# The last 42 value and 42 gate channels of a feed-forward share one block of 128 weight columns, with the order lists made anew

## The chip, the cores and the metric

One core of a Trainium2 chip runs the kernel in one launch. The metric is the device time of a run in microseconds; three runs of the kernel before took 845.84, 847.56 and 847.74 us, the median is 847.56 us. A profiled execution, with a trace of every instruction, took 846.65 us.

## The reference, cut to what matters

Eight samples of 256 tokens with 256 channels first go through a cross attention with 16 heads. Its result, normalised, goes through two layers of windowed attention (8 heads of 64) and a gated feed-forward with HID = 682 hidden channels. The feed-forward is what the change is about:

```python
HID = int(DIM * 4 * 2 / 3)                    # 682 = 5 * 128 + 42
h = (h - mu) / jnp.sqrt(var + 1e-05) * lg + lb
h = h @ w1 + b1                               # 256 -> 2 * 682
a, g = jnp.split(h, 2, axis=-1)
h = a * jax.nn.gelu(g, approximate=False)
x = x + h @ w2 + b2                           # 682 -> 256
```

## The kernel before, in words

**Two parts.** `cross_attention` does the eight samples and leaves the normalised result in DRAM. `layers` then does JOBS = 16 jobs (8 samples in layer 0, then the same 8 in layer 1); job j works on the 256 tokens of one sample. Both parts are software pipelines written for five queues: the matrix engine (PE), ACT, DVE, POOL, and SP, which issues most DMAs.

**What sets the order.** In `layers` each queue has a list: `PE_ORDER`, `ACT_ORDER`, `DVE_ORDER`, `POOL_ORDER`, `SP_ORDER`. An entry `(stage, ahead, g)` says that in turn k of the pipeline piece g of that stage is done for job k + ahead; `jobs(order)` walks the list once for each k. Each queue runs its own list strictly in order and waits on semaphores for what it needs, so the lists decide what stands behind what. There is no scheduler at run time.

**Precision.** Each product of two fp32 matrices is done as three matmuls: high part by high part, high by low, low by high (`products`). So each operand has a `hi` tile (ACT copies it) and a `lo` tile (DVE or POOL subtracts).

**The stages of PE for one job**, with the line of each: `turn_y` and `turn_h` (transpositions of 4 tiles, L1031), `project` (six pieces of 6 matmuls of 512 columns, L1050), `turn_qk` (four pieces, L1062), `scores` (four pieces, L1075), `turn_probs` (eight pieces of 3 transpositions, L1084), `values` (four pieces, L1097), `output` (two pieces, L1109), `hidden` (six pieces, L1126) and `down` (six pieces of 6 matmuls, L1137).

**The feed-forward.** `hidden` piece g makes 128 value channels in columns 0 to 255 of a PSUM bank and 128 gate channels in columns 256 to 511: 6 matmuls of 256 columns for each half, 12 in all. The last piece, g = 5, has only 42 channels of each kind, and takes the same 12 matmuls; the rest of its 128 weight columns is computed and not read:

```python
for a in range(2):
    for e, (w, x) in enumerate(products):
        for d in range(KD):
            c = a * HID + g * P
```

Behind it stand, for each piece: `gelu` on ACT (L1206, reads the gates), `gate_up` on DVE (L1368, multiplies with the values and frees the bank), `high_u` on ACT (L1213), `low_u` on POOL (L1262), and then `down` on PE. For g = 5 these four work on 42 partitions. `hidden` piece 0 waits for `low_z` on DVE (L1363), a subtraction with two operands in SBUF.

**Other stages that the prediction names.** On DVE: `rotate` (L1292 to L1297), `add_k` (L1306), `floor` (L1302), `scale_z` (L1358), `invert` (L1327), `stats` with a small copy (L1341 to L1347), `norm` (L1352). On POOL: `power` (L1232), `scale_k` (L1241), `add_q` (L1236), `divide` (L1247), `root` (L1251 to L1253). On SP: `shift`, five DMAs that move the block's result by one token and on which `stats` waits.

**Weights.** `fetch` brings a piece of one layer's weights from DRAM into a landing tile that lies on the `lo` tile itself, `take_high` copies the high part on ACT (L168), `take_low` subtracts in place on POOL (L176). Layer 1's pieces are fetched and split while job 7 and job 8 run: k, q, v, then wo, w1 and w2. Layer 1's w1 can be fetched only when job 7's last `hidden` is done, and job 8's first `hidden` waits for `take_low` of it.

**Banks.** Six PSUM banks go round among the stages of PE in the order of `PE_ORDER`; a piece waits until the reader of the piece before it in its bank is done.

## Time and profile before

| | value |
|---|---|
| median of 3 runs | 847.56 us |
| lowest, highest | 845.84, 847.74 us |
| profiled execution | 846.65 us |
| its span, first to last instruction | 844.9 us |
| PE busy | 772.4 us, 91% |
| DVE, ACT, POOL busy | 74%, 68%, 63% |
| granted clock of PE, mean over the span | 0.977 |
| chain that ended last, share of PE | 58% |

The span is what the trace shows; 1.75 us of the profiled execution lie around it. The cross attention fills about the first 215 us, then the 16 jobs follow. Start times are in us from the span's start. A row of the timeline joins instructions of one line and form that follow each other. In a row of PE the length of a matmul includes the part of it that overlaps its successor, so the pace is read from the starts of the rows and not from their lengths.

### The profile page before, as it was taken

Reading aid. Unit: us, or ns where it says so; the run is one execution under the profiler, and the core shown is the slowest. Engines: PE = TensorE matmul, PEld = TensorE weight load, DVE = VectorE, ACT = ScalarE, POOL = GpSimd, SP = SyncE. Lnnn points to the kernel's source line nnn. Section 1 sums busy time; section 2 is a strip of 40 time slices with the busy share of each in tenths; the row PEclk is TensorE's granted clock in tenths of the full one; section 3 lists DMA queues with packets and bytes.
Section 4 is the critical chain, followed back from the end, with each engine's and each line's share of the span. In section 5 each row is a group of like instructions: output and inputs, shape, how many; then the busy total and the mean of one; then the engine's idle time right before and its main releaser. Section 6 shows DMA issues by size and latency. Waiting matters only on the chain.

```text
span 844.9 us, 19786 instructions
## 1 busy us (share of the span) xinstructions
PE 772.4 (91%) x7152; PEld 674.1 (80%) x7152; DVE 625.5 (74%) x1742; ACT 572.5 (68%) x1400; POOL 528.8 (63%) x691
## 2 busy tenths in 40 slices
...
DMA packets 46304, 37.85 MB, mean 45 GB/s; under 512 B 11596, under 2 KB 44032, under 8 KB 46080
## 3 DMA queue, kind: packets, MB, share of 16 engines
...
## 4 chain that ended last, share of the span: by engine, by line
PE 58%; DVE 5%; ACT 4%; POOL 3%; issue 2%; SPq 1%; DMA 1%; POOLq 0%; DVEq 0%; ACTq 0%
PE l_ps L1126 15%; PE l_ps L1050 14%; PE l_ps L1137 6%; PE l_ps L1109 6%; PE l_ps L1097 5%; PE l_ps L1075 5%; PE l_ps L1084 4%; PE l_ps L1062 3%; PE l_ps L1031 1%; ACT l_probs L1187 1%; DVE l_probs L1322 1%; POOL r_w1lo L176 1%; ACT L1206 1%; DMA l_h<-l_zero_row 1%; DVE l_ssq L1284 1%
## 5 line engine op out<-in xcount | busy, mean ns | idle before, releaser
L1247 POOL TENSOR_TENSOR l_probs<-l_probs,l_share 128x128 f32<-128x128 f32 (+1 forms) x256 | 124.5, 516 | 81.8 <-DVE l_share L1327 81.8
L1187 ACT ACTIVATE l_probs<-l_probs,l_nm 128x128 f32<-128x128 f32 (+1 forms) x256 | 113.5, 445 | 23.0 <-DVE l_nm L1322 22.8
L1232 POOL TENSOR_TENSOR l_rnorm<-l_ssq,l_mhalf 128x8 f32<-128x8 f32 x64 | 104.4, 1638 | 37.1 <-DVE l_ssq L1302 36.8
L1322 DVE CUSTOM_DVE_ANT_0 l_probs<-l_ps,r_mask,l_rnorm 128x128 f32<-128x128 f32 (+1 forms) x256 | 93.0, 410 | 5.7 <-PE l_ps L1075 4.0
L1262 POOL TENSOR_TENSOR l_ulo<-l_uf,l_uhi 128x256 fp32r<-128x256 f32 x96 | 71.4, 745 | 26.6 <-ACT l_uhi L1213 26.3
L764 DVE TENSOR_REDUCE x_nm<-x_ps 128x2 f32<-128x512 f32 x128 | 79.9, 684 | 10.8 <-PE x_ps L508 9.4
L1126 PE MATMUL l_ps<-l_zThi,r_w1hi 128*128 128x256 f32 x384 | 83.7, 299 | 4.6 <-issue 4.3
L1193 ACT ACTIVATE l_probsT<-l_ps 128x384 f32<-128x384 f32 x128 | 58.3, 485 | 40.6 <-PE l_ps L1084 40.6
L1126 PE MATMUL l_ps<-l_zTlo,r_w1hi 128*128 128x256 f32 x384 | 76.9, 282 | 0.0
L1126 PE MATMUL l_ps<-l_zThi,r_w1lo 128*128 128x256 f32 x384 | 76.7, 281 | 0.0
L627 ACT ACTIVATE x_probs<-x_ps 128x512 f32<-128x512 f32 x128 | 66.1, 607 | 9.7 <-PE x_ps L535 8.8
L1050 PE MATMUL l_ps<-r_wqkvhi,l_yThi 128*128 128x512 f32 x192 | 64.3, 416 | 3.3 <-DVE l_uf L1368 1.6
L1126 PEld LDWEIGHTS l_ps<-l_zThi,r_w1hi 128*128 128x128 f32 x384 | 58.4, 188 | 9.9 <-issue 7.4
L1084 PE MATMUL l_ps<-r_ident,l_probs 128*128 128x128 f32 x384 | 63.0, 274 | 3.2 <-POOL l_probs L1247 2.7
L1050 PE MATMUL l_ps<-r_wqkvlo,l_yThi 128*128 128x512 f32 x192 | 61.1, 400 | 0.0
L1050 PE MATMUL l_ps<-r_wqkvhi,l_yTlo 128*128 128x512 f32 x192 | 60.9, 398 | 0.0
L1368 DVE SCALAR_TENSOR_TENSOR l_uf<-l_ps,r_b,l_gate 128x256 f32<-128x256 f32 x96 | 45.2, 471 | 20.6 <-ACT l_gate L1206 19.0
L1156 ACT ACTIVATE l_sq<-l_ps 128x512 f32<-128x512 f32 x64 | 37.9, 592 | 32.9 <-PE l_ps L1050 32.8
L1137 PE MATMUL l_ps<-r_w2hi,l_uhi 128*128 128x256 f32 x192 | 58.4, 304 | 1.2 <-POOL r_w2lo L176 1.1
L1126 PEld LDWEIGHTS l_ps<-l_zTlo,r_w1hi 128*128 128x128 f32 x384 | 59.4, 189 | 0.0
L1126 PEld LDWEIGHTS l_ps<-l_zThi,r_w1lo 128*128 128x128 f32 x384 | 59.0, 189 | 0.0
L1137 PE MATMUL l_ps<-r_w2hi,l_ulo 128*128 128x256 f32 x192 | 54.4, 283 | 0.0
(161 smaller groups left out, 2403.4 us busy)
## 6 DMA issues: line engine op xcount, KB each, us to landing
...
```

The costliest lines, as they stand in the source:

```text
L627: act.activation(probs[:, h % X_SLOTS, :], bank("scores", s, h)[:, :], ACT.Exp, scale=XD ** -0.5).then_inc(probs_ready.sem, 1)
L764: dve.tensor_reduce(nm[:, b, :, h], bank("max", s, h)[:, :].rearrange("p (t k) -> p t k", t=T), AX_X, ALU.max, negate=True).then_inc(max_r ...
L1050: mm = pe.matmul(bank("project", j, g)[:, :], yT[x][:, b, at:at + P], wqkv[w][:, d, COLUMNS[c] * INNER:(COLUMNS[c] + 1) * INNER], start=(e ...
L1084: mm = pe.transpose(bank("turn_probs", j, g)[:, i * P:(i + 1) * P], probs[:, g, i * P:(i + 1) * P], ident[:, :])
L1126: mm = pe.matmul(bank("hidden", j, g)[:, a * N:(a + 1) * N], w1[w][:, d, c:c + P], zT[x][:, b, d], start=(e == 0 and d == 0), stop=(e == 2 ...
L1137: mm = pe.matmul(bank("down", j, 0)[:, t * D:(t + 1) * D], u[x][:, g, t * P:(t + 1) * P], w2[w][:, g, :], start=(e == 0 and g == 0 and t = ...
L1187: last = act.activation(probs[:, g, at], probs[:, g, at], ACT.Exp, scale=-1.0, bias=nm[:, b, g, t:t + 1], accum_out=total[:, b, g, t:t + 1])
L1193: act.activation(probsT[:, g % SLOTS, :], bank("turn_probs", j, g)[:, 0:PAIRS_OF_TILES * P], ACT.Copy).then_inc(probsT_ready.sem, 1)
L1232: pool.tensor_tensor(rnorm[:, b, t, c], ssq[:, b, t, c], mhalf[:, :], ALU.pow).then_inc(norm_ready.sem, 1)
L1247: last = pool.tensor_tensor(p, p, share[:, b, g, t:t + 1].to_broadcast([P, (t + 1) * P]), ALU.mult)
L1262: pool.tensor_tensor(u[1][0:r, g], uf[0:r, g % 2], u[0][0:r, g].bitcast(F32), ALU.subtract).then_inc(u_lo.sem, 1)
L1322: last = dve.tensor_tensor_reduce(probs[:, g, at], bank("scores", j, g)[:, at], mask[:, at], rnorm[:, b, t, 1, g:g + 1], BIGGEST, ALU.add, ...
```

## The change

It does three things.

- **One block for the last channels.** The 42 value channels and the 42 gate channels of `hidden` piece 5 lie in one block of 128 weight columns, values from column 0, gates from column 64. The piece becomes 6 matmuls, which write one half of the bank; the values land in partitions 0 to 41, the gates in partitions 64 to 105. `gelu` and the biases of this piece work on partitions 64 to 105; `gate_up` reads the values at partition 0 and the gates at partition 64 and writes at partition 0.
- **w1 is fetched in four DMAs**, not one, to put the columns in this order: two of 640 columns and two of 42 (168 bytes in a row), and is split by two instructions in each of `take_high` and `take_low`, not one.
- **All five lists are new.** Every queue does the same stages; the lists begin at another point of the turn, and inside the turn some stages stand at other places.

The diff, with the lists cut to their first lines:

```diff
--- before.py
+++ after.py
@@ -47,6 +47,9 @@
 HID = int(D * 4 * 2 / 3)
 J = -(-HID // P)
 HID_LAST = HID - (J - 1) * P
+WHOLE = (J - 1) * P
+HALF = P // 2
+LAST = slice(HALF, HALF + HID_LAST)
 VW = 32
 MASKED = 1e30
 BIGGEST = 3e38
@@ -127,10 +130,10 @@
 
     wqkv = weights("wqkv", [P, KD, 3 * INNER])
     wo = weights("wo", [P, HP, D])
-    w1 = weights("w1", [P, KD, 2 * HID + P - HID_LAST])
+    w1 = weights("w1", [P, KD, 2 * WHOLE + P])
     w2 = weights("w2", [P, J, D])
     y_in = [Count(sem(f"y_in{b}"), [(j,) for j in range(JOBS) if j % 2 == b], 16) for b in range(2)]
-    weights_in = {piece: Count(sem("in_" + piece), [(l,) for l in range(LAYERS)], 32 if piece == "w2" else 16) for piece in PIECES}
+    weights_in = {piece: Count(sem("in_" + piece), [(l,) for l in range(LAYERS)], {"w1": 64, "w2": 32}.get(piece, 16)) for piece in PIECES}
     high, low = [{piece: Count(sem(name + piece), [(l,) for l in range(LAYERS)]) for piece in PIECES} for name in ("high_", "low_")]
     return Kept(ident, yn, table, b1, b2, ln, mask, wqkv, wo, w1, w2, sem("ident_in"), y_in, sem("table_ready"), sem("small_in"),
                 weights_in, high, low)
@@ -144,7 +147,7 @@
     if piece == "wo":
         return [[w[:, :, :]] for w in kept.wo]
     if piece == "w1":
-        return [[w[:, :, 0:2 * HID]] for w in kept.w1]
+        return [[w[:, :, 0:2 * WHOLE + HID_LAST], w[:, :, 2 * WHOLE + HALF:2 * WHOLE + HALF + HID_LAST]] for w in kept.w1]
     return [[w[:, 0:J - 1], w[0:HID_LAST, J - 1]] for w in kept.w2]
 
 
@@ -153,8 +156,17 @@
     if piece in "kqv":
         c = COLUMNS["kqv".index(piece)]
         sources = [io["wqkv"][l].rearrange("(k p) n -> p k n", p=P)[:, :, c * INNER:(c + 1) * INNER]]
-    elif piece in ("wo", "w1"):
+    elif piece == "wo":
         sources = [io[piece][l].rearrange("(k p) n -> p k n", p=P)]
+    elif piece == "w1":
+
+        source, landing = io["w1"][l].rearrange("(k p) n -> p k n", p=P), kept.w1[2]
+        for c in range(2):
+            engine.dma_start(landing[:, :, c * WHOLE:(c + 1) * WHOLE],
+                             source[:, :, c * HID:c * HID + WHOLE]).then_inc(kept.weights_in["w1"].sem, 16)
+            engine.dma_start(landing[:, :, 2 * WHOLE + c * HALF:2 * WHOLE + c * HALF + HID_LAST],
+                             source[:, :, c * HID + WHOLE:(c + 1) * HID]).then_inc(kept.weights_in["w1"].sem, 16)
+        return
     else:
         sources = [io["w2"][l, 0:(J - 1) * P].rearrange("(k p) n -> p k n", p=P), io["w2"][l, (J - 1) * P:HID]]
     for to, source in zip(parts_of(kept, piece)[2], sources):
@@ -195,7 +207,7 @@
             m = (J - 1) * P
             sp.dma_start(kept.b1[:, l, c, 0:J - 1], src[0:m].rearrange("(j p) -> p j", p=P),
                          allow_slow_non_contiguous=True).then_inc(done, 16)
-            sp.dma_start(kept.b1[0:HID_LAST, l, c, J - 1:J], src[m:HID].rearrange("(p j) -> p j", j=1),
+            sp.dma_start(kept.b1[LAST, l, c, J - 1:J], src[m:HID].rearrange("(p j) -> p j", j=1),
                          allow_slow_non_contiguous=True).then_inc(done, 16)
         sp.dma_start(kept.b2[:, l], io["b2"][l].partition_broadcast(P)).then_inc(done, 16)
         for c, name in enumerate(("ln_g", "ln_b")):
@@ -647,7 +659,7 @@
             pool.memset(va[:, :, :, :, XD:XD + 1], 1.0).then_inc(set_up, 1)
             for i in range(2):
                 pool.memset(kept.w2[i][:, J - 1].bitcast(F32), 0.0).then_inc(padded, 1)
-                pool.memset(kept.w1[i][:, :, 2 * HID:].bitcast(F32), 0.0).then_inc(padded, 1)
+                pool.memset(kept.w1[i][:, :, 2 * WHOLE + HID_LAST:].bitcast(F32), 0.0).then_inc(padded, 1)
 
             def root(s, i):
                 b = s % 2
@@ -793,41 +805,42 @@
 
 
 
-    PE_ORDER = [("project", 3, 0), ("project", 3, 1), ("project", 3, 2), ("turn_probs", 2, 4), ("turn_h", 1, 0),
...
-    ACT_ORDER = [("new_high", 0, 2), ("exp", 0, 4), ("gelu", -2, 4), ("high_y", 1, 0), ("copy_turned", 0, 0),
...
-    DVE_ORDER = [("max", 2, 1), ("add_y", 1, 0), ("max", 2, 2), ("invert", 2, 0), ("max", 2, 3), ("invert", 2, 1),
...
-    POOL_ORDER = [("divide", 2, 0), ("divide", 2, 1), ("new_low", -1, 5), ("new_low", 2, 0), ("divide", 2, 2),
...
-    SP_ORDER = [("shift", 0, 0), ("store_y", -1, 0), ("fetch_w2", -1, 0), ("store_out", -2, 0), ("fetch_wo", 1, 0),
...
+    PE_ORDER = [("hidden", 0, 5), ("turn_y", 3, 0), ("down", 0, 0), ("turn_probs", 2, 0), ("down", 0, 1), ("down", 0, 2),
...
+    ACT_ORDER = [("high_u", 1, 1), ("high_qk", 3, 1), ("gelu", 1, 2), ("high_o", 2, 1), ("new_high", 3, 1),
...
+    DVE_ORDER = [("invert", -1, 2), ("max", -1, 5), ("max", -1, 6), ("stats", -2, 0), ("low_y", 0, 0), ("gate_up", -3, 4),
...
+    POOL_ORDER = [("power", 2, 0), ("power", 2, 1), ("new_low", -1, 4), ("add_q", 2, 0), ("divide", 1, 7), ("power", 2, 2),
...
+    SP_ORDER = [("shift", 1, 0), ("fetch_w2", 0, 0), ("store_out", -1, 0), ("load_x1", 0, 0), ("store_y", 0, 0),
...
 
     def jobs(order):
 
@@ -1119,10 +1132,10 @@
                             pe.wait_ge(*kept.low["w1"].of(l))
                         pe.wait_ge(*z_lo.of(j, 0))
                     wait_emptied(pe, "hidden", j, g)
-                    for a in range(2):
+                    for a in range(2 if g < J - 1 else 1):
                         for e, (w, x) in enumerate(products):
                             for d in range(KD):
-                                c = a * HID + g * P
+                                c = a * WHOLE + g * P if g < J - 1 else 2 * WHOLE
                                 mm = pe.matmul(bank("hidden", j, g)[:, a * N:(a + 1) * N], w1[w][:, d, c:c + P], zT[x][:, b, d],
                                                start=(e == 0 and d == 0), stop=(e == 2 and d == KD - 1))
                     mm.then_inc(fills("hidden", j, g), 1)
@@ -1200,11 +1213,11 @@
                     act.wait_ge(*z_ready.of(j, 0))
                     act.activation(zT[0][:, b], z[:, :, :], ACT.Copy).then_inc(z_hi.sem, 1)
                 if stage == "gelu":
-                    r = P if g < J - 1 else HID_LAST
+                    rows, at = (slice(0, P), slice(N, 2 * N)) if g < J - 1 else (LAST, slice(0, N))
                     act.wait_ge(*full("hidden", j, g))
                     wait_for(act, uf_ready.of(j, g - 2) if g >= 2 else uf_ready.of(j - 1, g + J - 2))
-                    act.activation(gate[0:r, g % 2], bank("hidden", j, g)[0:r, N:2 * N], ACT.Gelu,
-                                   bias=b1[0:r, l, 1, g:g + 1]).then_inc(gate_ready.sem, 1)
+                    act.activation(gate[rows, g % 2], bank("hidden", j, g)[rows, at], ACT.Gelu,
+                                   bias=b1[rows, l, 1, g:g + 1]).then_inc(gate_ready.sem, 1)
                 if stage == "high_u":
                     r = P if g < J - 1 else HID_LAST
                     if j >= 1:
@@ -1362,11 +1375,11 @@
                     dve.wait_ge(*z_hi.of(j, 0))
                     dve.tensor_tensor(zT[1][:, b], z[:, :, :], zT[0][:, b].bitcast(F32), ALU.subtract).then_inc(z_lo.sem, 1)
                 if stage == "gate_up":
-                    r = P if g < J - 1 else HID_LAST
+                    r, rows = (P, slice(0, P)) if g < J - 1 else (HID_LAST, LAST)
                     dve.wait_ge(*gate_ready.of(j, g))
                     wait_for(dve, u_lo.of(j, g - 2) if g >= 2 else u_lo.of(j - 1, g + J - 2))
-                    dve.scalar_tensor_tensor(uf[0:r, g % 2], bank("hidden", j, g)[0:r, 0:N], b1[0:r, l, 0, g:g + 1],
-                                             gate[0:r, g % 2], ALU.add, ALU.mult).then_inc(uf_ready.sem, 1)
+                    dve.scalar_tensor_tensor(uf[0:r, g % 2], bank("hidden", j, g)[0:r, 0:N], b1[rows, l, 0, g:g + 1],
+                                             gate[rows, g % 2], ALU.add, ALU.mult).then_inc(uf_ready.sem, 1)
                 if stage == "add_down":
                     dve.wait_ge(*full("down", j, 0))
                     dve.wait_ge(*y1b_ready.of(j, 0))
```

**Where the lists move instructions.** PE, from the `turn_probs` piece ahead of `hidden` piece 5 to the first rows of `down`, before (L1126 is `hidden`, L1084 `turn_probs`, L1031 `turn_y`, L1137 `down`):

```order
L1084 MATMUL l_ps<-r_ident,l_probs 128x128 x3
L1126 MATMUL l_ps<-l_zThi,r_w1hi 128x256 x2
L1126 MATMUL l_ps<-l_zTlo,r_w1hi 128x256 x2
L1126 MATMUL l_ps<-l_zThi,r_w1lo 128x256 x2
L1126 MATMUL l_ps<-l_zThi,r_w1hi 128x256 x2
L1126 MATMUL l_ps<-l_zTlo,r_w1hi 128x256 x2
L1126 MATMUL l_ps<-l_zThi,r_w1lo 128x256 x2
L1031 MATMUL l_ps<-r_ident,r_yn 128x128 x4
L1084 MATMUL l_ps<-r_ident,l_probs 128x128 x3
L1137 MATMUL l_ps<-r_w2hi,l_uhi 128x256
```

The same place now, from the last rows of `hidden` piece 4 on; the lines are 13 higher:

```order
L1139 MATMUL l_ps<-l_zTlo,r_w1hi 128x256 x2
L1139 MATMUL l_ps<-l_zThi,r_w1lo 128x256 x2
L1139 MATMUL l_ps<-l_zThi,r_w1hi 128x256 x2
L1139 MATMUL l_ps<-l_zTlo,r_w1hi 128x256 x2
L1139 MATMUL l_ps<-l_zThi,r_w1lo 128x256 x2
L1044 MATMUL l_ps<-r_ident,r_yn 128x128 x4
L1150 MATMUL l_ps<-r_w2hi,l_uhi 128x256
L1150 MATMUL l_ps<-r_w2lo,l_uhi 128x256
L1150 MATMUL l_ps<-r_w2hi,l_ulo 128x256
L1150 MATMUL l_ps<-r_w2hi,l_uhi 128x256
```

Piece 5 has lost three of its six rows and stands right behind piece 4, `turn_probs` 0 and 1 stand behind the first and the fourth `down`.

DVE, from the end of `rotate` 1 to what stands behind `low_z`, before (L1306 is `add_k`, L1358 `scale_z`, L1330 `low_o`, L1363 `low_z`, L1284 the sum of squares):

```order
L1297 TENSOR_TENSOR l_rot<-l_ps,r_table 128x8x32
L1306 TENSOR_TENSOR l_rot<-l_rot 128x512
L1358 TENSOR_SCALAR l_z<-l_ps,r_ln 128x256 x2
L1327 RECIPROCAL l_share<-l_total 128x2
L1330 TENSOR_TENSOR l_klo<-l_ps,l_khi 128x512
L1363 TENSOR_TENSOR l_zTlo<-l_z,l_zThi 128x512
L1284 TENSOR_REDUCE l_ssq<-l_sq 128x8
```

and now:

```order
L1310 TENSOR_TENSOR l_rot<-l_ps,r_table 128x8x32
L1371 TENSOR_SCALAR l_z<-l_ps,r_ln 128x256 x2
L1319 TENSOR_TENSOR l_rot<-l_rot 128x512
L1376 TENSOR_TENSOR l_zTlo<-l_z,l_zThi 128x512
L1297 TENSOR_REDUCE l_ssq<-l_sq 128x8
L1340 RECIPROCAL l_share<-l_total 128x2
L1315 TENSOR_TENSOR l_ssq<-l_ssq,l_floor 128x8
```

`scale_z` has moved ahead of `add_k`, and `invert` 7 and `low_o` 0 behind `low_z`.

POOL at the change of layer, from the first two `power` of job 9 on, before (L1241 is `scale_k`, L1236 `add_q`, L1247 `divide`, L176 `take_low`):

```order
L1232 TENSOR_TENSOR l_rnorm<-l_ssq,l_mhalf 128x8 x2
L1241 TENSOR_TENSOR l_rot<-l_rot,l_rnorm 128x512
L176 TENSOR_TENSOR r_w1lo<-r_w_landing,r_w1hi 128x2x1364
L1236 TENSOR_TENSOR l_rot<-l_rot 128x512
L1247 TENSOR_TENSOR l_probs<-l_probs,l_share 128x128
L1247 TENSOR_TENSOR l_probs<-l_probs,l_share 128x256
L1232 TENSOR_TENSOR l_rnorm<-l_ssq,l_mhalf 128x8
L1236 TENSOR_TENSOR l_rot<-l_rot 128x512
L1241 TENSOR_TENSOR l_rot<-l_rot,l_rnorm 128x512
```

and now:

```order
L1245 TENSOR_TENSOR l_rnorm<-l_ssq,l_mhalf 128x8 x2
L188 TENSOR_TENSOR r_w1lo<-r_w_landing,r_w1hi 128x2x1322
L188 TENSOR_TENSOR r_w1lo<-r_w_landing,r_w1hi 128x2x42
L1249 TENSOR_TENSOR l_rot<-l_rot 128x512
L1260 TENSOR_TENSOR l_probs<-l_probs,l_share 128x128
L1260 TENSOR_TENSOR l_probs<-l_probs,l_share 128x256
L1245 TENSOR_TENSOR l_rnorm<-l_ssq,l_mhalf 128x8
L1254 TENSOR_TENSOR l_rot<-l_rot,l_rnorm 128x512
L1249 TENSOR_TENSOR l_rot<-l_rot 128x512
L1254 TENSOR_TENSOR l_rot<-l_rot,l_rnorm 128x512
```

`take_low` of w1 is two instructions and stands ahead of the first `scale_k`, which has moved behind the third `power`. The turns without weights are the same without those rows.

POOL, a little later, around `take_low` of layer 1's w2, before:

```order
L1262 TENSOR_TENSOR l_ulo<-l_uf,l_uhi 128x256
L1247 TENSOR_TENSOR l_probs<-l_probs,l_share 128x128
L1247 TENSOR_TENSOR l_probs<-l_probs,l_share 128x256
L1247 TENSOR_TENSOR l_probs<-l_probs,l_share 128x128
L1247 TENSOR_TENSOR l_probs<-l_probs,l_share 128x256
L176 TENSOR_TENSOR r_w2lo<-r_w_landing,r_w2hi 128x1280
L176 TENSOR_TENSOR r_w2lo<-r_w_landing,r_w2hi 42x256
L1247 TENSOR_TENSOR l_probs<-l_probs,l_share 128x128
L1247 TENSOR_TENSOR l_probs<-l_probs,l_share 128x256
```

and now:

```order
L1245 TENSOR_TENSOR l_rnorm<-l_ssq,l_mhalf 128x8
L1275 TENSOR_TENSOR l_ulo<-l_uf,l_uhi 128x256
L188 TENSOR_TENSOR r_w2lo<-r_w_landing,r_w2hi 128x1280
L188 TENSOR_TENSOR r_w2lo<-r_w_landing,r_w2hi 42x256
L1260 TENSOR_TENSOR l_probs<-l_probs,l_share 128x128
L1260 TENSOR_TENSOR l_probs<-l_probs,l_share 128x256
L1275 TENSOR_TENSOR l_ulo<-l_uf,l_uhi 128x256
L1260 TENSOR_TENSOR l_probs<-l_probs,l_share 128x128
```

It has moved from behind two `divide` pieces to ahead of the first.

Beside these places: of the pieces of `project`, `hidden` and `down` in a turn of PE, nine stood behind a transposition or `values`, and eleven do now (`down` 0, 1, 5, `project` 0, 3, 4, 5, `hidden` 0, 1, 2, 3). The two pairs of `values` stood behind `turn_probs`, and stand behind `down` 5 and `hidden` 2 now; `turn_qk` 0 stands behind `values` 3 and `scores` 0 behind `turn_qk` 3. On POOL, `take_low` of layer 1's q and v stand together behind `divide` 3, where they stood apart.

## Rows read from the trace of the kernel before

**Rows 1.** The page, busy time and share of the span, each engine.
```profile
PE 772.4 (91%) x7152; PEld 674.1 (80%) x7152; DVE 625.5 (74%) x1742; ACT 572.5 (68%) x1400; POOL 528.8 (63%) x691
```

**Rows 2.** Window of one job: length; busy PE, PEld, DVE, ACT, POOL; clock, DMA share, GB/s.
```profile
412.92:448.98 36.06, 36.06 (x298) 32.58 (x297) 28.87 (x88) 27.53 (x73) 25.15 (x35) 1.00 0.08 24
```

**Rows 3.** The chain that ended last: start, length; each job's output product (L1109).
```profile
448.98 3.02 PE l_ps L1109 x24
...
485.10 3.02 PE l_ps L1109 x24
...
523.74 3.02 PE l_ps L1109 x24
...
560.04 3.02 PE l_ps L1109 x24
...
602.22 3.02 PE l_ps L1109 x24
...
639.80 3.02 PE l_ps L1109 x24
```

**Rows 4.** Timeline of PE, two steady jobs: start, length, [idle before it and its releaser].
```profile
438.45 0.48 PE L1126 MATMUL l_ps<-l_zThi,r_w1hi 128*128 128x256 f32 x2
...
455.72 0.49 PE L1084 MATMUL l_ps<-r_ident,l_probs 128*128 128x128 f32 x3
455.96 0.49 PE L1126 MATMUL l_ps<-l_zThi,r_w1hi 128*128 128x256 f32 x2
456.29 0.40 PE L1126 MATMUL l_ps<-l_zTlo,r_w1hi 128*128 128x256 f32 x2
...
457.48 0.60 PE L1031 MATMUL l_ps<-r_ident,r_yn 128*128 128x128 f32 x4
...
476.06 0.49 PE L1084 MATMUL l_ps<-r_ident,l_probs 128*128 128x128 f32 x3
476.48 1.52 PE L1097 MATMUL l_ps<-l_probsT,l_v 128*64 128x256 f32 x16
```

**Rows 5.** Timeline of PE: the idle stretches between the first and the last job.
```profile
501.77 0.71 PE L1050 MATMUL l_ps<-r_wqkvhi,l_yThi 128*128 128x512 f32 x2 [1.64 <-DVE l_uf L1368]
...
590.11 0.47 PE L1126 MATMUL l_ps<-l_zThi,r_w1hi 128*128 128x256 f32 x2 [4.31 <-issue]
...
612.76 0.39 PE L1137 MATMUL l_ps<-r_w2hi,l_uhi 128*128 128x256 f32 x1 [1.12 <-POOL r_w2lo L176]
...
823.38 1.12 PE L1031 MATMUL l_ps<-r_ident,l_h 128*128 128x128 f32 x4 [4.77 <-DVE l_h L1352]
```

**Rows 6.** Timeline of POOL, a steady job and the change of layer.
```profile
417.93 3.77 POOL L1247 TENSOR_TENSOR l_probs<-l_probs,l_share 128x128 f32<-128x128 f32 x8 [3.85 <-DVE l_share L1327]
...
429.95 3.23 POOL L1232 TENSOR_TENSOR l_rnorm<-l_ssq,l_mhalf 128x8 f32<-128x8 f32 x2
433.15 1.04 POOL L1241 TENSOR_TENSOR l_rot<-l_rot,l_rnorm 128x512 f32<-128x512 f32 x1
...
581.27 6.04 POOL L176 TENSOR_TENSOR r_w1lo<-r_w_landing,r_w1hi 128x2728 fp32r<-128x2728 f32 x1
...
609.09 3.62 POOL L176 TENSOR_TENSOR r_w2lo<-r_w_landing,r_w2hi 128x1280 fp32r<-128x1280 f32 x2
```

**Rows 7.** Timeline of DVE, the same two places.
```profile
432.05 0.68 DVE L1306 TENSOR_TENSOR l_rot<-l_rot 128x512 f32<-128x512 f32 x1
...
435.02 1.90 DVE L1363 TENSOR_TENSOR l_zTlo<-l_z,l_zThi 128x512 fp32r<-128x512 f32 x1 [0.72 <-ACT l_zThi L1201]
...
582.13 7.88 DVE L1363 TENSOR_TENSOR l_zTlo<-l_z,l_zThi 128x512 fp32r<-128x512 f32 x1 [0.72 <-ACT l_zThi L1201]
```

**Rows 8.** Timeline of ACT and its DMA queue, second layer's w1.
```profile
569.42 0.37 ACTq L161 DMA_DIRECT2D r_w_landing<-in_w  x1
...
577.31 2.48 ACT L168 ACTIVATE r_w1hi<-r_w_landing 128x2728 fp32r<-128x2728 f32 x1
```

**Rows 9.** DMA issues: KB each, median us from issue to landing.
```profile
r_w_landing<-in_w ACTq DMA_DIRECT2D x1, 1364.0 KB, 5.7
```

61 lines of the change are left out of this document (31 added, 30 removed).

## The prediction

> **What bounds the kernel now.** I read the page first, and its busy times. PE is busy for 91% of the span and DVE, the next, for 74% [rows 1]. That is a mean over two parts of the program, so the window of one steady job of the second part comes next: PE is busy for all of its 36.06 us, at a granted clock of 1.00 (2.4 GHz), while DVE is busy for 28.9, ACT for 27.5 and POOL for 25.2 [rows 2]. The reader is to see that one engine is full and the others have 7 us or more to spare in each job. The chain of waits says the same in another way: it stays on PE, and the `output` piece of one job follows that of the job before by 36.12, 38.64, 36.30, 42.18 and 37.58 us [rows 3]. So a job costs 36.1 us of PE, and three jobs, those that split layer 1's weights, cost more: 2.5 us (q, k, v), 6.1 us (w1) and 1.5 us (w2).
>
> A full PE could hide short waits, since a matmul's recorded length reaches into its successor. The starts of the rows decide that: in `hidden` piece 5 the second pair of matmuls starts 0.33 us behind the first, and from there five pairs take 457.48 − 456.29 = 1.19 us, 0.238 each [rows 4]. That is an even pace of 0.119 us for one matmul, with no wait in it. The first pair is 0.09 us slower, and stands behind a transposition. PE is the bound, and its price for a matmul of 256 columns is 0.119 us.
>
> **The change part by part.**
>
> *Six matmuls fewer in each job.* 6 × 0.119 = 0.71 us of PE. In steady jobs nothing else covers PE's time, so it is gained in full. One job is an exception: at the end PE stands still for 4.77 us ahead of the last `turn_h` [rows 5], since the chain from the last `output` through SP's five DMAs to `norm` is longer than the PE work beside it. `hidden` 5 of job 14 lies beside that chain; what it saves lengthens the wait. So 15 of 16 count: −10.7 us.
>
> *What stands behind what on PE.* A piece behind a transposition or behind `values` pays about 0.09 us at its first pair [rows 4]. Eleven such pieces instead of nine: +0.18 us for each job. Against that, `values` started 0.42 us behind a `turn_probs` piece [rows 4], where three transpositions take 0.24 (the start of `hidden` behind `turn_probs` in the same rows), so each pair of `values` paid 0.17; now both stand behind matmuls. The trace shows no such neighbours, nor `turn_qk` behind `values`, nor `scores` behind `turn_qk`. Bounds: nothing for the `values` and nothing for the two others gives 0.18 − 0.34 = −0.16 us for a job; 0.17 for every one gives 0.18 + 0.34 = +0.52. I take +0.10, nearer the lower end, since most neighbours that the rows show cost 0.09 or less. Over 16 jobs: +1.6 us (−2.6 to +8.3).
>
> *Layer 1's w1.* `take_low` holds POOL for 6.04 us [rows 6], and DVE's `low_z`, issued in it, ends only after 7.88 us where it takes 1.90 in a steady job [rows 7]; `hidden` 0 of job 8 waits for it, and PE stands still for 4.31 us [rows 5]. This stays. The two instructions cover 2644 + 84 columns instead of 2728, so the work is the same and one more instruction starts. For its price, w2's pair took 3.62 us [rows 6] where 1280 columns at the pace of w1 would take 2.83: an upper bound of 0.8 us for the second instruction, with 0.2 as the lower one (84 of 2728 columns). On ACT the second one costs at most as much. `scale_k`, 1 us, no longer stands ahead of `take_low`; and the fetch is issued right behind `gelu` 5, not behind a table load and other work. The fetch itself: it took 5.7 us to land [rows 9], and ACT began to split it 577.31 − 569.42 = 7.9 us after its issue [rows 8]. Three more DMAs at 0.37 us of ACT's queue each [rows 8], and 512 rows of 168 bytes, may use up these 2.2 us; ACT's list leaves about as much between issue and `take_high` as before. I take −0.5 us for the place (−1.5 to +2).
>
> Short rows have a rule: "DMA: Bandwidth & Descriptors" of the Trainium skill (Specifications) puts the shortest transfer at full rate at 512 bytes, with a read, a change and a write back below it. No row here shows w1 in 168-byte rows; if these 512 rows cost what 512-byte rows cost, they would be 0.26 MB beside 1.4 MB, an estimate of about 1 us more by that page, which is inside the slack above.
>
> *Layer 1's w2.* Its `take_low`, 3.62 us, made PE wait 1.12 us [rows 6, 5]. Now it stands ahead of `divide` 0, where POOL is idle for 3.85 us in a steady job [rows 6]: it fits, if w2 has landed. −1.1 us (−1.5 to +2, the latter if the landing is late and ACT waits between two `high_qk`).
>
> *Layer 1's q, k, v.* PE waited 1.64 us for a bank whose reader is `gate_up` of `hidden` 5 [rows 5], which stands on DVE behind `stats`, while POOL does a `take_low`. Now q and v stand together behind `divide` 3, and it is `norm` that they can hold up. I expect the stall to move and not to go: 0 (−2.5, all of it gone, to +3, twice of it).
>
> *The rest.* w1's four DMAs in the first part are issued by SP, some 1.1 us later in all, with PE work of that part beside them: 0; if that cover is gone, 1.1. `gelu` and `gate_up` of piece 5 keep their size and only change partitions; DVE has 7 us of room in a job, so even twice their time is hidden. Fill and end of the pipeline do the same stages: 0 (±1).
>
> **Sum.** 846.65 − 10.7 + 1.6 − 0.5 − 1.1 = 835.95 us for the profiled execution. That execution lies 0.9 us under the median of the runs shown, so I forecast 836.9 us.
>
> **The rivals.**
>
> *Freed time becomes a wait.* The loops through ACT, DVE and POOL could be nearly as tight as PE, so that the new lists give back what the six matmuls save. For: `exp` 4 now stands behind `gelu` 5 and waits for a table load. Against: 7 us of room on DVE and 8.5 on ACT in each job [rows 2]. If all of the 10.7 us goes: 847.56 − 0.5 − 1.1, about 846; if half goes, 836.9 + 5.3 = 842.2.
>
> *`low_z` is held up in every job, and it gets slower.* The place is DVE's `low_z`, ahead of `hidden` 0. In job 8 it was held as long as POOL worked without a pause [rows 6, 7]; in a steady job too it took 1.90 us. There POOL has `add_q` and `divide` 7; now also the third `power` (3.23 / 2 = 1.6 us) and `scale_k` (1.04) stand behind these, instead of ahead or later [rows 6]. `low_z` ended at 436.92 [rows 7], and `hidden` 0 started at 438.45 [rows 4], 1.5 us later. Held for 1.6 + 1.0 = 2.7 us more than now, it makes PE lose 1.2 us in each job: 836.9 + 15 × 1.2 = 855 us. It is slower than before only from a hold of 1.5 + 0.7 = 2.2 us more than now. Against it: `divide` 7 waits for `invert` 7 and the third `power` for `floor` 2, both behind `low_z` on DVE now, so POOL must pause first.
>
> That such a hold exists is what "SBUF — State Buffer" of the Trainium skill (SBUF: two separate sides) states: DVE with two SBUF inputs and GpSimd share a pair of ports that the one who starts first keeps for its whole instruction. The trace agrees for `take_low` (7.88 us), but not for `power`: `add_k`, with two SBUF inputs, ran in 0.68 us at 432.05, in the middle of two `power` that filled POOL from 429.95 to 433.18 [rows 6, 7]. By the page, `add_k` would be held by `power` too; by the row it is not.
>
> *The change doesn't do what it says.* The six matmuls are gone from the built order; only PE's pace could differ, if the half bank cost more. Nothing in the rows speaks for it; it would fall into the first rival.
>
> **How the numbers follow.** The forecast has 0.78: 831 to 844 us. The low end takes the gain in full, the free side of the neighbours (−4.2 against my value) and some of the weight terms; the high end +6.7 from the neighbours at their worst, or half of the gain lost with a late landing. The first rival in full, 844 to 850, has 0.10; `low_z` and anything else that makes it slower 0.05; under 831 us 0.07. About 0.3% (2.5 us) is what a measurement of this kernel can tell from no change. Faster by more than that is under 845.0: 0.78 + 0.07 and a little of the first rival, 0.87. Within it 0.08, slower 0.05.
>
> **What would show it.** Right: `output` follows `output` by 35.3 to 35.6 us in steady jobs, PE has 96 matmuls fewer and stays full in those windows; `hidden` 5 takes 0.71 us; the wait ahead of the last `turn_h` is some 0.7 us longer; no wait for w2's `take_low`; a wait of about 4 us ahead of `hidden` 0 of job 8. Wrong: new idle time on PE in each steady job (the first rival, or `low_z` if it stands ahead of `hidden` 0); a steady period over 35.7 with no idle time means that I priced the neighbours wrongly; a longer stall at w1 with `take_high` waiting for the landing means that the short rows cost more than the slack.

## The result, and the profile after

The changed kernel takes **860.56 us** (median of 4 runs, 857.84 to 862.74), where the kernel before takes 846.7 us beside it. The ratio is 1.0162, with a 95% interval of 1.0127 to 1.0196: 13.9 us slower, where 836.9 us was forecast and 844 us was the top of the range.

First the windows of the changed kernel. The first two rows are one job each, from `output` to `output`; the third is a piece of the second (length; busy time of PE, PEld, DVE, ACT, POOL; clock, DMA share, GB/s):

```profile
689.57:725.71 36.14, 35.67 (x292) 31.92 (x291) 29.52 (x88) 28.21 (x73) 26.51 (x36) 1.00 0.11 31
725.71:764.89 39.18, 37.18 (x291) 33.00 (x291) 28.77 (x88) 28.50 (x73) 26.44 (x36) 0.96 0.10 28
739.28:743.96 4.68, 4.68 (x15) 3.75 (x16) 2.94 (x9) 3.53 (x12) 4.06 (x9) 0.64 0.00 0
```

A quiet job, one without a late DMA and without weights to split, takes 36.14 us with six matmuls fewer, no less than the 36.06 of before [rows 2], and PE is no longer full: 35.67 of 36.14 us. Some jobs take 39 us, and in them the full clock is not always granted (0.96 over the second job, 0.64 in the piece). What PE waits for, between 340 and 802 us (total, times, longest):

```profile
PE l_ps L1097 <- DVE l_nm L1335: 13.8, 10, 3.3
PE l_ps L1139 <- DVE l_rot L1310: 4.6, 2, 3.6
```

The first is `turn_probs` piece 2, which takes the PSUM bank of the last `scores` piece, and `max` 7 on DVE (L1335) is the reader that empties it. That was so before too. Why `max` 7 comes late is told by the chain that ended last, here through one job (start, length):

```profile
689.57 3.06 PE l_ps L1122 x24
...
692.73 0.70 DVE l_y L1348
...
693.44 0.36 SPq L1003
...
693.90 0.69 SPq L1010
...
696.30 0.58 SPq L1013
...
696.92 1.72 DMA l_h<-l_zero_row
698.66 0.77 DVE l_stats L1354 x2
...
700.26 0.47 DVE l_uf L1381
...
701.06 0.40 DVE l_probs L1335
...
701.61 0.52 PE l_ps L1097 x3
...
725.71 3.06 PE l_ps L1122 x24
```

`output`, then `add_y` on DVE, `load_y` and the five DMAs of `shift` on SP, the landing of the last of them, `stats`, `low_y`, `gate_up` 4, `max` 7, and `turn_probs` 2. That is 12.04 us from the start of `output`; PE's work from there to the next `output` is 725.71 − 701.61 = 24.10 us. The sum is the job's 36.14 us: a loop that closes once in each job, and `hidden` 5 is not in it, but beside its DMAs. DVE's timeline at that place, changed kernel:

```profile
697.25 0.08 DVE L1335 DVE_READ_ACCUMULATOR2_ANT l_nm<- 128x1 f32 x1
698.66 0.75 DVE L1354 BATCH_NORM_STATS2 l_stats<-l_h 128x6 f32<-128x256 f32 x2 [1.33 <-DMA l_h<-l_zero_row]
...
699.69 0.66 DVE L1293 TENSOR_TENSOR l_yTlo<-l_ps,l_yThi 128x512 fp32r<-128x512 f32 x1
700.26 0.47 DVE L1381 SCALAR_TENSOR_TENSOR l_uf<-l_ps,r_b,l_gate 128x256 f32<-128x256 f32 x1
...
700.98 0.48 DVE L1335 CUSTOM_DVE_ANT_0 l_probs<-l_ps,r_mask,l_rnorm 128x256 f32<-128x256 f32 x1
```

and in the kernel before (the last `max` ended at 457.46; the first row is SP's last issue of the shift):

```profile
456.32 0.58 SPq L1001 DMA_DIRECT2D l_h<-l_zero_row  x1
```

```profile
458.92 0.69 DVE L1280 TENSOR_TENSOR l_yTlo<-l_ps,l_yThi 128x512 fp32r<-128x512 f32 x1 [1.46 <-ACT l_yThi L1150]
459.53 0.15 DVE L1327 RECIPROCAL l_share<-l_total 128x2 f32<-128x2 f32 x1
459.60 0.46 DVE L1368 SCALAR_TENSOR_TENSOR l_uf<-l_ps,r_b,l_gate 128x256 f32<-128x256 f32 x1
459.98 0.74 DVE L1341 BATCH_NORM_STATS2 l_stats<-l_h 128x6 f32<-128x256 f32 x2
```

Before, the last DMA landed 1.64 us after its issue, at 457.96, and `stats` was reached at 459.98: 2.02 us of slack. Now `stats` stands ahead of `low_y`, `gate_up` 4 and `max` 7, and starts 0.02 us after the landing in each of the 16 jobs. All slack is gone, and everything on DVE behind `stats` hangs on a landing.

**A late landing now goes straight to PE.** In the job of 39.18 us the last DMA was issued at 733.07 and landed 3.24 us later, not 1.7. Packets by queue while that DMA was under way, in the job at 697 and then in the late one:

```profile
q1 hardware_dynamic: 116, 0.02, 6.4%
```

```profile
q1 hardware_dynamic: 381, 0.28, 25.5%
q8 instruction: 1, 0.02, 2.1%
```

The late one shares its time with a packet of 16 KB of the queue that fetches instructions. Most of the 0.28 MB beside it is `store_out` (256 KB), which SP issues 0.6 us behind the zeros in both jobs; the longer window takes in its start, so these rows alone don't tell one cause from the other. Then PE waited 1.99 us, and ran at half clock:

```profile
736.80 0.49 PE L1097 MATMUL l_ps<-r_ident,l_probs 128*128 128x128 f32 x3
739.28 0.52 PE L1097 MATMUL l_ps<-r_ident,l_probs 128*128 128x128 f32 x3 [1.99 <-DVE l_nm L1335]
739.55 0.84 PE L1063 MATMUL l_ps<-r_wqkvhi,l_yThi 128*128 128x512 f32 x2
740.20 1.05 PE L1063 MATMUL l_ps<-r_wqkvlo,l_yThi 128*128 128x512 f32 x2
741.05 1.05 PE L1063 MATMUL l_ps<-r_wqkvhi,l_yTlo 128*128 128x512 f32 x2
741.90 1.05 PE L1063 MATMUL l_ps<-r_wqkvhi,l_yThi 128*128 128x512 f32 x2
```

Two matmuls of 512 columns take 0.85 us here, which is 1.2 GHz; the first piece of `project` takes 741.90 − 739.55 = 2.35 us, where the next job's at full clock takes 1.47. The two slow pieces cost 1.6 us on top of the wait.

Where the time went, by job (the table below): from the first `output` to the last the changed kernel's trace is 19 us longer than that of before. The four jobs whose shift landed late (jobs 3, 8, 9 and 12, after 3.50, 4.25, 3.73 and 3.24 us) have 12 of them, job 8 with w1's own waits in it; the first two jobs have 2.9, the job of q, k, v and the one behind it 3.5. The first `output` came 2.6 us earlier than before, which takes some of it back.

### The profile page after: what moved, and what is told of

Read it like the earlier page. It is cut to its first block, busy times and chain, and to the rows that moved or that the text cites. A ratio compares the mean times of both kernels' runs of the same rounds, so it can differ in the third digit from the quotient of the medians.

```text
span 859.6 us, 19604 instructions
## 1 busy us (share of the span) xinstructions
PE 769.0 (89%) x7056; PEld 666.2 (78%) x7056; DVE 630.3 (73%) x1742; ACT 581.9 (68%) x1402; POOL 523.4 (61%) x693
## 4 chain that ended last, share of the span: by engine, by line
PE 47%; DVE 11%; SPq 5%; DMA 5%; issue 2%; ACT 2%; POOL 1%; POOLq 0%; DVEq 0%; ACTq 0%
PE l_ps L1063 14%; PE l_ps L1139 11%; PE l_ps L1122 5%; PE l_ps L1110 5%; PE l_ps L1097 4%; DMA l_h<-l_zero_row 3%; PE l_ps L1150 3%; PE l_ps L1075 3%; PE l_ps L1088 2%; SPq L1012 1%; DVE l_probs L1335 1%; DVE l_y L1348 1%; DVE l_stats L1354 1%; SPq L1011 1%; DMA r_yn<-y 1%
## 5 line engine op out<-in xcount | busy, mean ns | idle before, releaser
L1335 DVE CUSTOM_DVE_ANT_0 l_probs<-l_ps,r_mask,l_rnorm 128x128 f32<-128x128 f32 (+1 forms) x256 | 93.7, 409 | 5.2 <-PE l_ps L1088 3.5
L1139 PE MATMUL l_ps<-l_zThi,r_w1hi 128*128 128x256 f32 x352 | 78.2, 304 | 4.8 <-DVE l_rot L1310 4.8
L1097 PE MATMUL l_ps<-r_ident,l_probs 128*128 128x128 f32 x384 | 63.1, 276 | 15.6 <-DVE l_nm L1335 14.6
L1063 PE MATMUL l_ps<-r_wqkvhi,l_yThi 128*128 128x512 f32 x192 | 68.4, 438 | 5.5 <-DVE l_yTlo L1293 3.7
L1139 PE MATMUL l_ps<-l_zTlo,r_w1hi 128*128 128x256 f32 x352 | 71.5, 285 | 0.0
L1139 PE MATMUL l_ps<-l_zThi,r_w1lo 128*128 128x256 f32 x352 | 71.1, 284 | 0.0
L1097 PEld LDWEIGHTS l_ps<-r_ident,l_probs 128*128 128x128 f32 x384 | 45.8, 141 | 23.4 <-issue 17.2
L1063 PE MATMUL l_ps<-r_wqkvlo,l_yThi 128*128 128x512 f32 x192 | 63.0, 410 | 0.0
L1139 PEld LDWEIGHTS l_ps<-l_zThi,r_w1hi 128*128 128x128 f32 x352 | 54.6, 192 | 7.9 <-issue 5.8
L1139 PEld LDWEIGHTS l_ps<-l_zTlo,r_w1hi 128*128 128x128 f32 x352 | 55.0, 192 | 0.0
L1139 PEld LDWEIGHTS l_ps<-l_zThi,r_w1lo 128*128 128x128 f32 x352 | 54.9, 191 | 0.0
L1226 ACT ACTIVATE l_uhi<-l_uf 128x256 fp32r<-128x256 f32 x96 | 39.0, 412 | 23.4 <-DVE l_uf L1381 22.7
```

The source lines that it names most:

```text
L1063: mm = pe.matmul(bank("project", j, g)[:, :], yT[x][:, b, at:at + P], wqkv[w][:, d, COLUMNS[c] * INNER:(COLUMNS[c] + 1) * INNER], start=(e ...
L1097: mm = pe.transpose(bank("turn_probs", j, g)[:, i * P:(i + 1) * P], probs[:, g, i * P:(i + 1) * P], ident[:, :])
L1139: mm = pe.matmul(bank("hidden", j, g)[:, a * N:(a + 1) * N], w1[w][:, d, c:c + P], zT[x][:, b, d], start=(e == 0 and d == 0), stop=(e == 2 ...
L1335: last = dve.tensor_tensor_reduce(probs[:, g, at], bank("scores", j, g)[:, at], mask[:, at], rnorm[:, b, t, 1, g:g + 1], BIGGEST, ALU.add, ...
```

## The experiments

Theory A, formed from this profile: the new lists, not the block, cost the time, by a loop through the shift that has no slack left. (The loop turned out to be the larger part of that price and not all of it, see e5.) Theory B: the block of 128 columns costs. The kernel before is run beside each; ratios are to it, with 95% intervals.

| run | us | ratio (interval) |
|---|---|---|
| e1, new lists alone | 859.6 | 1.0131 (1.0100 to 1.0162) |
| e2, block alone | 838.75 | 0.9895 (0.9877 to 0.9913) |
| e3, change, `stats` later | 869.33 | 1.0269 (1.0246 to 1.0292) |
| e4, change, zeros first | 862.82 | 1.0167 (1.0141 to 1.0193) |
| e5, change, zeros ahead of `load_y` | 848.54 | 1.0014 (1.0000 to 1.0029) |
| e9, change, two DMAs more | 883.64 | 1.0436 (1.0411 to 1.0461) |
| e12, change, `max` 7 ahead of `stats` | 857.76 | 1.0115 (1.0095 to 1.0136) |
| e6, block alone, zeros ahead | 837.84 | 0.9893 (0.9872 to 0.9913) |
| e8, block alone, two DMAs more | 843.82 | 0.9958 (0.9940 to 0.9976) |
| e7, e6 with `gate_up` 5 ahead of `stats` | 841.88 | 0.9933 (0.9915 to 0.9952) |
| e10, e7 with w2 split earlier | 838.95 | 0.9898 (0.9877 to 0.9920) |
| e11, e6 with w2 split earlier | 838.16 | 0.9885 (0.9861 to 0.9908) |

**e1 and e2, the change taken apart.**

```diff
  e1: before.py with PE_ORDER, ACT_ORDER, DVE_ORDER, POOL_ORDER and SP_ORDER of after.py
  e2: after.py with the five lists of before.py
```

> The kernel before (12 matmuls in hidden piece 5, w1 in one DMA) with the five new lists. Theory A, the loop through the shift: with the new lists DVE stands in stats until SP's five shift DMAs have landed, and the max behind it frees the bank of turn_probs 2; the period of 36.08 us is that loop's (27.15 us of PE from turn_probs 2 to the end of output, 8.9 us around PE), and hidden 5 lies beside the chain, not in it. Then six matmuls more cost nearly nothing: output follows output by 36.1 to 36.3 us, the wait ahead of turn_probs 2 shrinks from 0.6 us to about 0, and the time is that of the change, 858 to 864 us. Theory B, the block of 128 columns itself costs (gates at partition 64, half a bank, w1 in four DMAs): the time is that of before, 847 to 850 us. By the terms of my prediction, which take PE as the bound, it would be the change plus 10.7 us, 871 us.

> The changed kernel with the five lists of before. Theory A: in the lists of before stats started 2.0 us behind the last landing of the shift, and 0.7 us less of PE between output and stats leaves 1.3; PE stays full, and 15 x 0.71 = 10.7 us are gained: 836 to 840 us, output follows output by 35.3 to 35.5 us. Theory B, the block itself costs: 855 us or more.

The lists alone cost 12 us; on top of them six matmuls fewer in each job give nothing (859.6 against 860.56 us, and the intervals of the two ratios overlap). With the old lists the block gives 8.7 us. Theory B falls. One quiet job of e1, then one of e2:

```profile
453.60:489.70 36.10, 36.08 (x300) 32.48 (x297) 27.75 (x87) 28.12 (x72) 25.66 (x34) 1.00 0.20 67
```

```profile
669.81:705.22 35.41, 35.41 (x291) 31.88 (x291) 29.59 (x88) 27.93 (x73) 27.36 (x37) 1.00 0.10 31
```

In e1 PE is full in a quiet job, and loses time in the others; in e2 each quiet job is 0.7 us shorter and PE stays full. Start of `output` to start of the next, from the same PE rows of each kernel:

| job | before | e1 | change | e2 |
|---|---|---|---|---|
| 0 to 1 (fill) | 32.0 | 35.2 | 34.1 | 31.8 |
| 2 to 3 | 36.3 | 36.0 | 36.4 | 35.4 |
| 3 to 4 | 36.0 | 37.9 | 39.5 | 35.4 |
| 5 to 6 | 36.1 | 36.1 | 36.1 | 35.4 |
| 6 to 7 (q, k, v) | 38.6 | 40.6 | 40.0 | 38.9 |
| 7 to 8 | 36.3 | 37.8 | 38.5 | 37.5 |
| 8 to 9 (w1) | 42.2 | 45.5 | 46.8 | 41.6 |
| 9 to 10 (w2) | 37.6 | 37.3 | 38.4 | 37.5 |
| 11 to 12 | 36.1 | 37.0 | 36.1 | 35.4 |
| 12 to 13 | 36.1 | 36.0 | 39.2 | 35.4 |

From the first `output` to the last, e1's trace is 15 us longer than that of before. About 4 us of them lie in the first two jobs, 3.5 in the job of q, k, v and the one behind it, 3.4 in the job of w1, and 5 in three jobs with a late landing (3, 11 and 13). Not all of that goes through the shift: in the first job PE waited 2.93 us for `low_y`, and in the job of q, k, v twice for POOL's `take_low` (0.80 and 0.89 us) and once for `rotate` (1.05 us).

**e4, e5, e9: the loop made shorter and longer.** In e4 the zeros are issued first in `shift`, ahead of its wait for `add_y`. In e5 they are a stage of their own, ahead of `load_y`:

```diff
+                if stage == "zero":
+                    if j >= 2:
+                        sp.wait_ge(*(y_out[b].of(j - 2) if j - 2 < B else out_ready.of(j - 2, 0)))
+                    else:
+                        sp.wait_ge(set_up, 8)
+                    sp.dma_start(h[0:1, b, 0, P:D], zero_row[:, :]).then_inc(shifted[b].sem, 16)
...
-                ("fetch_wo", 2, 0), ("load_y", 4, 0)]
+                ("fetch_wo", 2, 0), ("zero", 2, 0), ("load_y", 4, 0)]
```

In e9 (and e8) the one DMA of zeros is three DMAs, of 48, 48 and 32 columns.

> The changed kernel, and the fifth DMA of the shift (512 bytes of zeros) is issued first, ahead of SP's wait for add_y; so the last issue of the chain is 0.6 us earlier. Theory A: the loop is shorter by 0.58 + 0.05 us, so the period falls from 36.08 to 35.45 or so though PE has the same work; time 860.6 - 14 x 0.6 = 852 us, and a few us less if landings of the last DMA no longer come late (846 to 853). If the loop through the shift is not the bound (theories B and C), nothing changes: 858 to 862 us.

e4 changed nothing, and tells nothing on theory A: its edit did not shorten the chain. `load_y` stands ahead of `shift` on SP and waits for the same `add_y` (L1003 in the chain above), so five issues still followed it. e5 mends that.

> The changed kernel with the shift's fifth DMA (the zeros) as a stage of its own in SP's list, ahead of load_y, whose wait for add_y had kept it on the chain in the run before this one. Theory A, the loop through the shift: the last of the remaining four DMAs is issued 0.6 us earlier, the period of an undisturbed turn falls from 36.08 to about 35.45 us (there PE's own work ends it), the wait of 0.6 us ahead of turn_probs 2 is gone in those turns; turns with a late landing still wait. Time 846 to 853 us. Without a loop through the shift nothing changes: 858 to 862 us.

> The same three DMAs in the changed kernel with its own lists. Theory A: nothing takes the 1.2 us in; the period of an undisturbed turn goes from 36.08 to 37.3 us, 14 turns or so: 875 to 882 us, with stretches at half clock behind the longer waits perhaps more. If the shift is no bound: 860 to 863 us.

One quiet job of e5, then one of e9:

```profile
680.05:715.88 35.83, 35.64 (x293) 31.90 (x291) 29.54 (x88) 28.12 (x73) 26.52 (x36) 1.00 0.10 31
```

```profile
704.50:741.90 37.40, 35.65 (x292) 31.86 (x290) 29.14 (x88) 28.40 (x73) 26.46 (x37) 1.00 0.10 30
```

PE has the same work in both. The waits for `max` 7 in e5 and then in e9, same stretch as above:

```profile
PE l_ps L1100 <- DVE l_nm L1338: 5.0, 10, 0.9
```

```profile
PE l_ps L1098 <- DVE l_nm L1336: 29.1, 12, 5.4
```

1.2 us more of chain makes a quiet job 1.2 us longer (37.3 to 37.4 us), and the run 23 us longer: a little over the 875 to 882 us expected, with half clock behind four of the longer waits in the same stretch, and three times in the first two jobs. That is the loop shown, and e5 shows it from the other side, but for a smaller step: a quiet job of e5 takes 35.8 us, 0.3 less than in the change and not the expected 0.6, since there `low_y` starts at 689.93, 0.26 us late, behind ACT, whose chain `exp`, table load, `gelu` 4 and 5, `high_y` ends at that moment. It is a second loop, 0.3 us shorter than the first.

So 0.6 us less of chain is not what the 12 us of e5 come from. From the first `output` to the last, e5's trace is 15.6 us shorter than that of the change, and 12.1 of them are in jobs 3, 8, 9 and 12. In the change these four landings were late (3.50, 4.25, 3.73 and 3.24 us after the issue); in e5 they took 2.56, 2.17, 1.66 and 1.71, and but for job 3 no packet of 16 KB of the instruction queue lay in their time. The price of late landings is thus shown better than the price of the shorter chain, and the one edit changed both. What the edit doesn't give back is the rest of the lists' price: e5 is still 9.8 us over e2, the same block with the old lists (848.54 against 838.75 us). In the traces that is 0.4 us in each quiet job, 2.2 in the first two jobs, 2.5 at q, k, v and behind it, and 1.4 at w1.

**e6 and e8, the same edits where there is slack.**

> The same edit on the changed kernel with the lists of before, where stats starts 1.9 us behind the last landing. Theory A: steady turns stay at 35.4 us; only the fill and the end, where stats waits for the landing (slack 0.02 us in jobs 0 and 15), get 0.6 us shorter each: 836.5 to 838.7 us. If the shift were a bound here too, 830 us.

> The changed kernel with the lists of before, and the zeros of the shift written by three DMAs in place of one: the chain is longer by 2 x 0.6 = 1.2 us. Theory A: the 1.9 us between landing and stats take it in; steady turns stay at 35.4 us, fill and end lose 1.2 us each, and a turn with a late landing loses up to 1.2: 840 to 844 us.

Quiet jobs stay at 35.4 us in both (35.4 to 35.6 in e8). The same edit of 1.2 us costs 23 us with the new lists, and 5 with the old ones. That pair is the cleanest evidence for the missing slack.

**e3 and e12, DVE's list.**

```diff
  e3, DVE_ORDER
-                 ("stats", -2, 0), ("low_y", 0, 0), ("gate_up", -3, 4), ("invert", -1, 3), ("max", -1, 7)
+                 ("low_y", 0, 0), ("gate_up", -3, 4), ("invert", -1, 3), ("max", -1, 7), ("stats", -2, 0)
  e12, DVE_ORDER
+                 ("max", -1, 7), ("stats", -2, 0), ("low_y", 0, 0), ("gate_up", -3, 4), ("invert", -1, 3)
```

> The changed kernel with stats on DVE put back behind low_y, gate_up 4, invert 3 and max 7, where it stood in the list of before. Nothing else moves. Theory A: the wait ahead of turn_probs 2 (14.6 us in 11 places) is gone, and with it the stretches in which project runs at half clock (each costs about 2 us); period 35.3 to 35.6 us, time 838 to 846 us. Rival C, the new lists are too tight elsewhere too (the wait moves to norm and turn_h, or to low_z): 852 to 861 us, with another wait of about 0.6 us in each job.

It got slower by 9 us; theory A's number was wrong here, rival C's wait is what came, and more of it. e3's wait for `turn_probs` shrank to 3.2 us, and another took its place:

```profile
PE l_ps L1139 <- DVE l_rot L1310: 17.2, 12, 7.3
```

`hidden` 0 takes the bank of `project` 3 in the new PE list, whose reader is `rotate` 2, 15 to 16 us of DVE work behind `stats` (in the old list it took that of `turn_h`, whose reader `scale_z` stands earlier). In e3 `stats` stands behind `low_y`, which waits for `high_y` on ACT, and so it starts 2.5 us after the landing. A quiet job takes 37.6 us. The slack of before can't be bought back by one entry.

> The changed kernel with one entry of DVE's list moved: max 7, 0.74 us, stands ahead of stats, where DVE is idle for 1.33 us, and no longer behind gate_up 4. stats keeps its place and still starts at the landing. Theory A, sharpened by the runs so far: turn_probs 2 takes the bank that max 7 empties, and hidden 0 the bank that rotate 2 empties, both behind stats; with max 7 ahead, turn_probs 2 no longer waits, and rotate 2 comes 0.7 us earlier. An undisturbed turn takes 35.3 to 35.5 us, PE full; a late landing costs less than before but still something, through rotate 2 and hidden 0; no half clock behind turn_probs 2. Time 843 to 850 us. Rival: ACT's chain (max, exp, gelu, high_y, low_y), which held the run with the zeros ahead at 35.8 us a turn, is the bound here too: 35.8 to 35.9 us, 851 to 856 us.

Quiet jobs take 35.6 to 35.9 us and the wait at `turn_probs` 2 is gone, as sharpened. The time, 857.8 us, is not, and it misses both the 843 to 850 us of theory A and the rival's 851 to 856: the four late landings (3.4 to 4.8 us) now hold `project` 0, which takes the bank that `gate_up` 4 empties, and `hidden` 0, and outside job 8 such a job still takes 37.3 to 37.9 us. `max` 7 was one of several DVE steps behind `stats` that empty banks for PE; `gate_up` 4 and 5 and `rotate` 2 are still there.

**e7, e10, e11, the weights' waits.**

```diff
  e7, DVE_ORDER of e6
-                 ("gate_up", 0, 4), ("stats", 1, 0), ("gate_up", 0, 5), ("norm", 1, 0),
+                 ("gate_up", 0, 4), ("gate_up", 0, 5), ("stats", 1, 0), ("norm", 1, 0),
  e10 and e11: ("new_high", -2, 5) ahead of ("high_u", -1, 2) on ACT, ("new_low", -1, 5) ahead of ("divide", 2, 0) on POOL
```

> The changed kernel with the lists of before, the zeros ahead, and on DVE gate_up 5 ahead of stats (they change places). In job 8 PE waited 1.8 us for a bank whose reader is gate_up 5, behind stats, while POOL split v's weights. Theory A: that wait is gone, nothing else changes: 1.8 us less than the 837.84 of the run with the zeros ahead, 835 to 837.5 us. Rival: the wait is POOL's hold on DVE itself and only moves to project's next piece: 837 to 839 us.

> The same, and layer 1's w2 is split earlier: take_high on ACT ahead of high_u 2, take_low on POOL ahead of divide 0, where POOL stands idle for 4.1 us. If it fits, PE's wait of 1.8 us for w2 is gone: 833.5 to 836 us. Rival: the split of w2 on ACT makes exp 0 later by 1.7 us, and turn_probs waits instead: no change.

> The changed kernel with the lists of before and the zeros ahead (837.84 us), and w2's split earlier on ACT and POOL, as in the run before this one, but with stats and gate_up 5 left in their old order. There the earlier w2 was worth 2.9 us (838.95 against 841.88), here the same: 835 to 836.5 us, PE waits for no w2. If the gain came out of the wait that the exchange of gate_up 5 and stats had made, 837 to 838.5 us.

e7 took away the wait of 1.8 us (at `project` for job 8, between `output` 6 and 7 in the table), but that stretch became only 0.2 us shorter, as waits of 0.3 and 0.5 us came in its place. And it cost 3 to 4 us over the run, where 0.3 to 2.8 us less was expected: in each quiet job of layer 1 there is now a wait of 0.4 us at `turn_qk` for `scale_k` on POOL, and the jobs take 36.0 us. I put that down to `stats` and `norm` coming half a microsecond later, which was not tried by itself. e10 and e11 have no wait for w2, and the job from 9 to 10 is 2 us shorter; e10 is 2.9 us better than e7, but not at its 833.5 to 836 us. Over the whole run e11 can't be told from e6: its 838.16 us is the rival's number, though its trace shows the gain that the expectation named. The best versions, e2, e6 and e11, beat the kernel before by the same 1.1%, and the changed kernel by 2.6%.

## Why the prediction was wrong

**The step that failed** is the first of the change: "In steady jobs nothing else covers PE's time, so it is gained in full." Its term is −10.7 us; with the new lists it measured nothing (e1 to the change, 859.6 to 860.56 us). It was read off a full PE. PE was full, but the loop through the shift had 2.0 us of slack in the old DVE list, and I took that list's slack over to a new list. The terms for the lists failed with it: +1.6, −0.5 and −1.1 us add up to nothing, and e1 measured 12.1 us. The first line of the new DVE list, in the diff ahead of the prediction, has the new place of `stats`; the prediction followed `low_z`, `hidden` 5 and `take_low` there, and never asked how late a landing `stats` could stand. In the same way "7 us of room on DVE and 8.5 on ACT" was no argument against the first rival: idle time in a job says nothing of where in the job it lies. DVE idles 1.33 us in front of `stats` and is late right behind it.

**The first rival** was the right kind, and its bound was wrong. It ended where all of the gain is lost, 846 us. A loop without slack also passes on each late landing, and a wait can then bring slow clock; the first jobs and those of q, k, v lost besides. The lists alone made the kernel 12 us slower.

**What held.** 0.119 us for a matmul: `hidden` 5 takes 0.71 us in every job of the change (0.80 in e2, where it stands behind a transposition), and e2 gained 8.7 us of my 10.7; the job of q, k, v and the one after it took back about 3 us in its trace (38.9 and 37.5 us, where 37.9 and 35.6 would be before less 0.7), and the first part, which varies, hides the rest. The wait ahead of the last `turn_h` was to grow by 0.7 us; it fell, from 4.77 to 4.31 us in the change and 4.34 in e2. *Neighbours on PE*: e1's quiet jobs take 36.0 us against 36.1, so it was −0.1 a job, inside the bounds (and the first pair of `values` had stood behind `turn_h`, not behind `turn_probs`, which are both transpositions). *w2*: the wait is gone in the change, as forecast. *w1*: missed, +4.6 us and not −0.5. `low_z` is free of POOL, but `add_k` is not, in the changed kernel:

```profile
591.72 6.64 POOL L188 TENSOR_TENSOR r_w1lo<-r_w_landing,r_w1hi 128x2644 fp32r<-128x2644 f32 x2
```

```profile
592.13 6.01 DVE L1319 TENSOR_TENSOR l_rot<-l_rot 128x512 f32<-128x512 f32 x1
...
600.91 0.41 DVE L1310 TENSOR_TENSOR l_rot<-l_ps,r_table 128x256 f32<-128x256 f32 x1
```

```profile
601.47 0.77 PE L1139 MATMUL l_ps<-l_zThi,r_w1hi 128*128 128x256 f32 x2 [3.60 <-DVE l_rot L1310]
```

`take_low` held `add_k` for 6 us, `rotate` 2 came behind it at 600.91, and `hidden` 0 waited for its bank, 3.1 us longer than for the weights. PE's idle time ahead of it is still no more than before: 3.60 us, against 4.31 [rows 5]. The loss lies elsewhere: 3.28 us at `turn_probs` 2 of the same job, whose shift landed after 4.25 us, beside w1's own transfers, and half clock behind both waits, some 3 us more of it than before. The short rows cost nothing that reached PE: the last of w1's four DMAs landed 6.7 us after the first issue, at 582.4, and ACT split them at 588.7. *q, k, v*: +1.4, or +2.1 beside the 0.7 that the block was to save, inside its bounds; the job behind it took 2.2 us more as well, with a wait of 1.79 us for `load_y` that no term names. *Fill and end*, 0 (±1): missed, the first two jobs took 2.9 us more (3.9 in e1). **The second rival**, `low_z` held by `power` and `scale_k`, did not come: its mean is 0.85 us, where it was 1.93.

"SBUF — State Buffer" of the Trainium skill (SBUF: two separate sides) says that a DVE instruction with two SBUF inputs and a GpSimd one that reads SBUF shut each other out. The trace agrees for `take_low` (6.01 us, above), and again not for `power`: `floor`, with two operands in SBUF, ran in 0.17 us at 708.26, inside the first of two `power` of 1.64 us each. POOL's and DVE's rows of the changed kernel:

```profile
706.87 3.27 POOL L1245 TENSOR_TENSOR l_rnorm<-l_ssq,l_mhalf 128x8 f32<-128x8 f32 x2
```

```profile
708.26 0.17 DVE L1315 TENSOR_TENSOR l_ssq<-l_ssq,l_floor 128x8 f32<-128x8 f32 x1
```
